# Measuring the second expert's weights later, and writing the zero rows of the expert lists earlier

## The diff under test

It has two parts. The sums of squares of expert 1 leave the first step; they are taken in the second step, in two pieces, one after the exponentials of the channel attention and one after the copy of `pT_sb`, and 18 products on a blank tile (`warm_up(WARM_T)`) go. The pads are placed by the count of seven images instead of eight, and are three times as long (384 rows, since the last image can add 256 to a list); SyncE issues them before it loads early tiles 6 and 7. The last image's rows are written after the pads, by GpSimd, and ahead of tile 1's result instead of behind it.

```diff
--- before.py
+++ after.py
@@ -44,7 +44,7 @@
 H_EXP, W_EXP = 10, 14
 EXPONENT = 0x7F800000
 FC_EXP = 5
-WARM_A, WARM_T = 32, 18
+WARM_A = 32
 WARM_L1 = (36, 14, 4, 14)
 TINY = 1e-15
 ACT_LO = (5, 6, 7)
@@ -350,8 +350,9 @@
 
             eng.wait_ge(S["cnt_i_ok"], 1)
             for e in experts:
-                row = eng.value_load(cnt_i[0:1, e:e + 1], min_val=e * CAP, max_val=e * CAP + TOK)
-                eng.dma_start(xrows[bass.ds(row, P), :], padb[:, :]).then_inc(S["pad_in"], 16)
+                row = eng.value_load(cnt_i[0:1, e:e + 1], min_val=e * CAP, max_val=e * CAP + TOK - HW)
+                eng.dma_start(xrows[bass.ds(row, HW + P), :].rearrange("(b p) c -> p b c", p=P),
+                              padb[:, :].unsqueeze(1).to_broadcast([P, 1 + T, ROW])).then_inc(S["pad_in"], 16)
 
         block = ctx.enter_context(nc.Block())
 
@@ -456,12 +457,11 @@
                 load_tile(tile(0, u))
             store(image(last, 1))
 
+            pad(sp, range(E))
             for j in range(RING, EARLY):
                 load_tile(tile(0, j))
-            pad(sp, range(E))
 
             sp.wait_ge(S["tab_ok"], 1)
-            sp.wait_ge(S["pad_in"], 16 * E)
             sp.wait_ge(S["spare_in"], 16 * (SPARE + 1))
             for sem in SCAT_A:
                 sp.wait_ge(sem, 16 * T * TOPK * (N // 2))
@@ -601,10 +601,11 @@
                                      o_sb[:, t.u, :], None, compute_op=ALU.add).then_inc(SCAT_C[t.u % 2], 16)
 
             pool.wait_ge(S["fafter_ok"], 1)
-            for j in range(2):
-                scatter(tile(0, j))
+            scatter(tile(0, 0))
+            pool.wait_ge(S["pad_in"], 16 * E)
+            alone()
             scatter_rows(last_image)
-            for j in range(2, EARLY):
+            for j in range(1, EARLY):
                 scatter(tile(0, j))
             for sem in T2_ST:
                 pool.wait_ge(sem, 16 * (N // 2))
@@ -647,12 +648,20 @@
                 act.wait_ge(S["qk_mm"], 2 * l0.n + 1)
                 copy(qk_sb[:, 0, :], B_QK[0][:, 0:2 * C], L0_SCALE).then_inc(S["qk_ev_a"], 1)
 
-            def measure(l0):
+            def measure_fc(l0):
 
                 act.wait_ge(RAW_IN[l0.p], 32 * (l0.k + 1))
                 alone()
                 squares(l0, 0, W_A, W_D)
+
+            def measure_pr(l0):
+
                 squares(l0, 1, W_D, W_END)
+
+            def measure(l0):
+
+                measure_fc(l0)
+                measure_pr(l0)
 
             def larger_pr(l1):
 
@@ -712,6 +721,8 @@
                 if prepare is not None:
                     prepare()
                     queries(image(0, 1))
+                if second:
+                    measure_fc(l0)
                 if l1 is not None:
                     act.wait_ge(S["u_mm"], l1.n + 1)
                     copy(u_sb[:, :, :], bank(B_U, CB, 2, HW)).then_inc(S["u_ev"], 1)
@@ -742,9 +753,10 @@
                     copy(z_sb[:, :, :], bank(B_Z, P, T, C)).then_inc(S["z_ev"], 1)
                     act.wait_ge(S["pt_mm"], l1.n + 1)
                     copy(pT_sb[:, :, :], bank(B_PT, P, T, HW)).then_inc(S["pT_ev"], 1)
+                if second:
+                    measure_pr(l0)
                 if prepare is not None:
                     measure(image(0, 0))
-                    measure(image(0, 1))
                 if l0 is None:
                     rows_turned(tile(0, 0))
                 if rt is not None:
@@ -1196,6 +1208,8 @@
                                            bpr_s[:, bass.ds(e_pr, 1), :].rearrange("p e c -> p (e c)"), ALU.mult, ALU.add).then_inc(S["os_ok"], 1)
                     v.tensor_copy(o_dst[:, pr.u:pr.u + 1], xg[:, pr.u, COL_DST:COL_DST + 1].bitcast(I32))
 
+            dve.wait_ge(S["cnt_ok"], N - 1)
+            v.tensor_copy(cnt_i[:, :], cnt[0:1, (N - 1) % 2, :]).then_inc(S["cnt_i_ok"], 1)
             dve.wait_ge(S["w_b_in"], 16)
             first = [tile(0, j) for j in range(EARLY + 1)]
             known = known_early
@@ -1212,8 +1226,6 @@
             tile_step(first[4], None, None, first[1], known)
             weights(last_image)
             place(last_image, B_RT_LAST)
-            dve.wait_ge(S["cnt_ok"], N)
-            v.tensor_copy(cnt_i[:, :], cnt[0:1, N % 2, :]).then_inc(S["cnt_i_ok"], 1)
             tile_step(None, first[3], first[2], None, known)
             late_counts()
             tile_step(first[5], first[4], first[3], first[2], known)
@@ -1350,7 +1362,6 @@
                     pe.wait_ge(S["wr_steps"], 1)
                     mm(B_SUM[:, SUM_AT + 4:SUM_AT + 5], ones_f[:, :], wr_maxp[:, :], start=True, stop=True).then_inc(S["wr_mm"], 1)
                     sums(l1)
-                    warm_up(WARM_T)
                 if prepare is not None:
                     prepare()
                 if l1 is not None and l0 is None:
```

## What the kernel has to compute

```python
x = _L0_conv_ref(x, ...)                       # attention over channels, + x
t = _to_tokens(x)
t = t + _L1_attn_ref(_ln_t(t), ...)            # attention over tokens
t = t + _L1_ffn_ref(_ln_t(t), ...)             # mixture of experts
# in _L1_ffn_ref:
probs = jax.nn.softmax(x @ Wr + br, axis=-1)
topk_w, topk_i = jax.lax.top_k(probs, 2)
for e in range(8):
    w = jnp.sum(jnp.where(topk_i == e, topk_w, 0.0), axis=-1)
    he = jax.nn.gelu(x @ Wfc[e] + bfc[e], approximate=True) @ Wproj[e] + bproj[e]
    out = out + w[:, None] * he
```

## The kernel as it stood

| | us |
|---|---|
| time, median of 3 runs (314.65 to 314.98) | 314.95 |
| the profiled execution: its time, its span | 314.9, 313.0 |
| TensorE busy in the span | 285.9 (91%) |
| second step of the images, on TensorE | about 21 to 38 |
| first late tile's rows turned on TensorE | 192.45 |
| late tiles | 192 to 305 |
| granted TensorE clock, 24 to 44 and 150 to 200 | 1.00 |

### Profiler output for the unedited kernel

The page is one execution under the profiler, slowest core; times in us unless marked ns, Lnnn a source line. Parts: engine busy times, 40 slices in busy tenths (PEclk is TensorE's granted clock), DMA queues, the critical chain, the costliest instruction groups (busy, mean ns, idle before and its releaser), DMA issues.

```text
span 313.0 us, 9905 instructions
## 1 busy us (share of the span) xinstructions
PE 285.9 (91%) x2967; PEld 253.9 (81%) x2968; DVE 236.9 (76%) x790; ACT 218.8 (70%) x476; POOL 142.2 (45%) x153
## 2 busy tenths in 40 slices
PE   7988999999999999999778986999999999999950
PEld 6866879787887978788667985998999999999940
DVE  2335887888879798898978996787888888788750
ACT  2357688686768769686496994687777777868720
POOL 5000040172734536172757484333574574565461
PEclk9999999999999999999999999999999999999996
DMA  6996263518172553900241355332344454253322
GB/s 182 307 312 160 65 240 117 185 38 293 39 259 80 162 190 78 314 26 28 63 115 47 70 149 88 53 55 40 58 68 56 60 73 61 43 74 51 38 25 25
DMA packets 27051, 34.32 MB, mean 110 GB/s; under 512 B 4112, under 2 KB 24244, under 8 KB 26004
## 3 DMA queue, kind: packets, MB, share of 16 engines
q1 hardware_dynamic: 19876, 27.02, 29.0%
q0 software_dynamic: 7152, 7.02, 15.2%
HBM read 23.16 MB, written 10.87 MB: 109 GB/s over the span
## 4 chain that ended last, share of the span: by engine, by line
PE 51%; DVE 16%; DMA 11%; issue 7%; SPq 5%; ACT 3%; POOL 2%; POOLq 1%; DVEq 1%; ACTq 0%
PE ps L1456 14%; PE ps L1466 12%; PE ps L1236 6%; PE ps L1237 5%; DMA out<-o_sb,o_dst 5%; DMA raw<-w_ffn 4%; PE ps L1392 3%; DVE st L813 2%; PE ps L1322 2%; PE ps L1415 2%; PE ps L1416 1%; POOL h_sb L569 1%; SPq L353 1%; PE ps L1371 1%; DMA early<-xrows 1%
## 5 line engine op out<-in xcount | busy, mean ns | idle before, releaser
L600 POOL DMA_INDIRECT out<-o_sb,o_dst x39 | 69.5, 1781 | 60.6 <-DMA out<-o_sb,o_dst 32.3
L1456 PE MATMUL ps<-xt_sb,raw 128*128 128x128 f16 x1170 | 71.6, 219 | 3.3 <-issue 1.9
L1456 PEld LDWEIGHTS ps<-xt_sb,raw 128*128 128x128 f16 x1170 | 66.6, 98 | 4.2 <-issue 4.0
L1466 PE MATMUL ps<-w_hi,raw 128*128 x468 | 62.3, 247 | 2.2 <-DVE raw L1188 2.2
L1188 DVE SCALAR_TENSOR_TENSOR raw<-raw,g_sc 128x512 f16<-128x512 f32 x78 | 44.7, 614 | 20.6 <-ACT raw L780 20.5
L775 ACT ACTIVATE raw<-ps,inv_fc 128x512 f32<-128x512 f32 x78 | 41.1, 579 | 27.4 <-PE ps L1456 27.4
L1466 PE MATMUL ps<-w_lo,raw 128*128 x234 | 57.6, 246 | 0.0
L780 ACT ACTIVATE raw<-raw,g_sc 128x512 f16<-128x512 f32 x78 | 43.6, 613 | 0.0
L1466 PEld LDWEIGHTS ps<-w_hi,raw 128*128 128x128 f16 x468 | 38.1, 98 | 5.0 <-issue 2.6
L549 POOL DMA_INDIRECT xrows<-pay,dst x32 | 35.1, 1097 | 12.6 <-issue 12.6
L643 ACT ACTIVATE w_hi<-raw,w_sc 128x768 f32 (+3 forms) x32 | 31.9, 1008 | 5.1 <-DVE w_sc L864 5.1
(11 more groups left out here) (222 smaller groups left out, 574.5 us busy)
## 6 DMA issues: line engine op xcount, KB each, us to landing
raw<-w_ffn SPq DMA_DIRECT2D x8, 1344.0 KB, 7.0
early<-xrows SPq DMA_DIRECT2D x39, 97.0 KB, 2.0
raw<-w_ffn SPq DMA_DIRECT2D x8, 384.0 KB, 5.0
xcm<-x_cm SPq DMA_DIRECT2D x8, 192.0 KB, 4.6
xtm<-x_tm SPq DMA_DIRECT2D x8, 192.0 KB, 4.7
out<-t SPq DMA_DIRECT2D x8, 192.0 KB, 2.5
xrows<-padb SPq DMA_DIRECT2D x15, 97.0 KB, 9.3
out<-padb SPq DMA_DIRECT2D x8, 96.0 KB, 3.4
```

The lines of the kernel that those rows point to most:

```text
L600: g.indirect_dma_start(out, bass.IndirectOffsetOnAxis(o_dst[:, t.u:t.u + 1], 0), o_sb[:, t.u, :], None, compute_op=ALU.add).then_inc(SCAT_ ...
L1456: last = mm(bank(B_FC[fc.g][h], P, b - a, P)[:, f - a, :], w[:, fc.g, at + f * P:at + (f + 1) * P], xt_sb[:, fc.g, x, :], start=i == 0, st ...
L1466: last = mm(B_PR[pr.g][:, 0:C], gs[:, pr.g, f, :], w[:, bass.ds(e_pr, 1), at + f * C:at + (f + 1) * C].rearrange("p e c -> p (e c)"), star ...
```

## Expected

TensorE, busy 91% of the span, was taken as the bound, with gains only where it stands still on the chain setting the end. 314.95 - 1.1 - 2.1 = 311.8; with a little lost in result writes, 312.0 us, range 310.8 to 313.8.

## On the chip

Change in run time: -1.3%.

| | before | after |
|---|---|---|
| time, median of 4 runs (range), us | 314.8 (314.4 to 314.98) | 311.15 (310.97 to 311.48) |
| ratio, with its 95% interval | | 0.9868 (0.9829 to 0.9906) |
| span of the profiled execution, us | 313.0 | 309.3 |
| third step's first product on TensorE, us | 37.84 | 36.31 |
| tile 8's rows turned, us | 192.45 | 188.42 |

The kernel became faster by 3.65 us by the medians, and by 314.95 x 0.0132 = 4.2 us by the ratio, whose interval reaches from 3.0 to 5.4 us. In the two profiled executions TensorE's last product comes 3.67 us earlier, and two stretches of the trace hold all of that; what makes up the rest of the 4.2 us, no trace shows.

A forecast was written before the change was run, and what follows sets the result against it.

The forecast's parts named there:

- the gain is about 1.1 us: Second step: squares moved behind the exponentials let ScalarE's larger halves end near 32.0 instead of 33.1 us, gaining about 1.1 us.
- The second term: Passage to the late tiles: earlier pads let tile 8 load in time, so all 2.08 us of TensorE's wait go.
- The loss of about 0.2 us: Chain of result writes: a little is lost there, taking the sum of 311.8 us to 312.0 us.
- the first term: Second step: the gain of about 1.1 us from the squares moved behind the exponentials.
- The counter-case: Early tiles 6, 7 and last image's rows: tripled pad bytes delay them, about 316.4 us; slower by over 0.2%: chance 0.08.
- The clock: Second step: the 18 blank products filled a wait that shrinks, so without them the clock stays at 1.00.

## Afterwards

### Why the prediction was right in direction and small in size

**The cause.** The change made the kernel 3.65 us faster (314.8 to 311.15 us) because two waits of TensorE went. One was for `hT_sb` in the second step. With that part alone (squares moved, blank products gone), the trace shows the stretch from ScalarE's first `v_sb` copy to the third step's queries 1.52 us shorter (28.10 to 26.58); the time, 313.39 us beside 314.86, is by itself not clear of noise. The other was the 2.08 us for tile 8's rows before the late tiles: with the early pads alone the kernel took 311.71 us beside 314.86, and the stretch from TensorE's turn of tile 1 to its end was 2.48 us shorter (2.11 in the whole change). In the profiled executions 1.53 and 2.11 make 3.64 of the 3.67 us by which TensorE ends earlier. The forecast was 2.95 us less.

**The step that failed: "the gain is about 1.1 us" for the second step.** It was 1.53. The prediction took it from ScalarE, as the lead of the larger halves and the exponentials behind them, and put the 18 removed blank products at nothing but a question of the clock. TensorE set the end: from its first product on `hT_sb` to the end of the step it had no gap of more than 0.13 us, before and after, and 1.53 of the 1.56 us by which that product came earlier (27.68 to 26.12) reached the end. Two things brought it forward. With the blank products put back into the changed kernel the stretch took 27.02 us: the moved squares alone are worth 1.08 us (28.10 to 27.02), and the removed products, which would now have stood in front of `hT_sb`, 0.44 us (27.02 to 26.58). That 1.08 lies so near the predicted 1.1 is luck. In that run TensorE's start was set by the end of the blank products, and ScalarE's copy of `u_sb` waited for TensorE; in the prediction ScalarE's squares held `u_sb` back. ScalarE's own times were off as well: `u_sb` was to start at 29.1 and the exponentials after the larger halves at 32.0, and they started at 28.22 and 31.63. Neighbouring ScalarE rows overlap by about 0.1 us (1.48 us from 26.76 on in front of a next row that starts before its end), so adding up their durations gives too much.

**What the prediction did not see in that term.** Part of it is chance. With the old order kept, the same stretch took 28.10 us in one execution and 27.03 in another, in which expert 1's weights landed 1.63 us earlier, and 27.02 in a third, in which ScalarE had no wait for them (the first products had run 2 us late there, which gave the load that much more time); in four with the new order and no blank products it took 26.57 or 26.58. The whole first part is worth 1.5 us where the weights are late and 0.45 where they are not, and this 0.45 is that of the blank products; the moved squares then bring nothing. How often the weights are late, three traces with the old order can't tell.

**The second term, 2.1 us for tile 8's wait, held.** Its reason, that the pads sat in front of tile 8's load, held too: with the last image's rows moved ahead of tile 1's result but the pads left late, the kernel stayed at 314.78 us beside 314.86. The wait varies, though: with late pads it was 2.08, 1.57 and 1.55 us in three executions. Two details did not hold. The last of the last image's rows were to be written about 2 us earlier and were written 1.67 us earlier (183.45 to 181.78), the first 1.44 us; their places were ready 1.60 us earlier (176.40 to 174.80), so the second step's lead is nearly all of it: GpSimd waited for the pads until 177.61 us. And the rows' place ahead of tile 1's result, counted as a gain, is worth little: with that order undone in the change the kernel took 311.56 us and TensorE waited 0.25 us for tile 8.

**The loss of about 0.2 us set aside for the result writes did not come.** Late in the tiles GpSimd's writes were as far ahead as TensorE: the last began at 301.62 us instead of 305.32, 3.70 us earlier. This and the 0.43 us missing in the first term are nearly all of the difference between the forecast 2.95 us and the 3.67 us of the traces.

**The counter-case, that the pads' bytes hold up tile 6 and the last image's rows, is real and was near.** The rows went 2.6 us after their places were known, against 1.0 us with no pads to wait for, so the pads held GpSimd by about 1.6 us; it stayed hidden because TensorE had work until 188.4 us. With pads of 512 rows the hidden wait came out: 1.75 us for tile 8, and 312.85 us beside 315.26 before. By the Trainium skill, page "DMA: Bandwidth & Descriptors", section "Issuing engines are not separate DMA queues", DMAs of all issuing engines run on the same 16 DMA engines and interleave. The trace agrees: from 165 to 175 us, under SyncE's pads, the share of the 16 engines' time was 1.07, against 0.28 before. With tile 1's result put ahead of the rows again, GpSimd waited 4.74 us for a result write that it had issued under the pads to land, and 2.87 us for one issued behind them in the whole change; with the longer pads tile 6's load came 0.64 us late.

**The clock** stayed at 1.00 around the removed products, as predicted.

### What to carry to other kernels

When work is moved off the front of a step, find the engine that runs gapless from there to the step's end, and take the gain as the shift of its first instruction; a lead on another engine in between is not the measure, and rows that overlap are to be read by their starts. When a load gates work in an early step, one trace is one draw of when it lands: price the wait for it apart from the rest of the change. Work that only fills a wait is to be priced anew once the wait shrinks: the 18 blank products cost nothing before and 0.44 us after. A transfer moved ahead of its last input (here by covering every place that the missing input could add) pays if its larger size still ends before the next gate; check how much of that room is left, as in the profiled execution here it was under 1 us.

### What the runs showed of the hardware that was not expected

**The first products at half speed.** In three of the eight executions the first query products took twice as long, though the profile's windows show a granted clock of 1.00 there (4 to 10 us). TensorE's timeline of the changed kernel with tile 1's result ahead of the last image's rows, and of the whole change:

```profile
6.33 1.49 PE L1250 MATMUL ps<-wqk_s,xcm 97*128 97x384 f32 x2
```

```profile
5.86 0.81 PE L1249 MATMUL ps<-wqk_s,xcm 97*128 97x384 f32 x2
```

This moved ScalarE's first `v_sb` copy from 9.7 to 11.7 to 11.95 us, and the rest with it: about 2 us of the kernel that belong to no edit. In all three TensorE had come out of the 32 blank products and waited 0.17 to 0.37 us for the first image; but with the blank products of the second step back it had waited 0.18 us, with the squares alone 0.53 and in the kernel before 0.74, and there every pair from the second on ran at full speed (0.81 us), so the wait does not explain it.

**A short fall of the clock.** In four of the eight executions (squares alone, pads alone, and the whole change with tile 1's result ahead of the rows or with the blank products back) the granted clock fell to half, 1.2 of 2.4 GHz, for about 3 us in front of the first tiles. Windows of 1 us with the squares alone (window, length, busy time and count of each engine, granted clock, DMA share, GB/s):

```profile
154.00:155.00 1.00, 0.70 (x11) 0.56 (x11) 0.76 (x3) 1.00 (x5) 1.00 (x1) 1.00 0.58 152
...
156.00:157.00 1.00, 1.00 (x12) 1.00 (x11) 0.87 (x8) 0.97 (x3) 0.69 (x2) 0.50 0.21 73
157.00:158.00 1.00, 1.00 (x12) 1.00 (x11) 0.07 (x1) 1.00 (x5) 0.97 (x3) 0.50 0.32 59
158.00:159.00 1.00, 1.00 (x6) 1.00 (x6) 0.84 (x7) 0.98 (x2) 0.49 (x3) 0.75 0.65 183
```

Just before, TensorE had short products and idle pieces, the longest 1.14 us; the kernel before and the whole change have the same and kept 1.00. From the third step's queries to the turn of tile 1 it cost 0.90 us with the squares alone (159.49 - 36.31 = 123.18, against 158.59 - 36.31 = 122.28), and 0.61 us with tile 1's result ahead of the rows (161.41 - 38.52 = 122.89, against 122.28). It came with and without the 18 blank products, so they are not what prevents it; what does stays open.

**More bytes, a later end, and a spread as large.** Pads of 2.3 MB let GpSimd go 16.6 us after their first issue in the whole change (161.00 to 177.61), and 15.5 and 15.1 us in two other executions (162.02 to 177.51 with the early pads alone, 162.28 to 177.36 with the blank products back); pads of 3.1 MB let it go after 18.4 us (162.97 to 181.37).
